# Key and value projections of five head pairs issued as two column tiles of 64

## The chip, the cores and the metric

The kernel runs on all 8 cores of one Trainium2 chip. Each core holds 256 of the 2048 query rows and does the whole network for them, with no exchange between cores. The metric is device microseconds of the slowest core. The profile shows one execution on the slowest core, core 5.

## The reference, cut to what matters

Two layers stand behind each other, each with a cross attention to a context of 1601 rows and a feed-forward part; all have a width of 256. The change lies in the second cross attention:

```python
HIDDEN, HEADS, HEAD_DIM = 256, 16, 64
q = (query @ w_q).reshape(B, Q, HEADS, HEAD_DIM).transpose(0, 2, 1, 3)
k = (key @ w_k).reshape(B, Kl, HEADS, HEAD_DIM).transpose(0, 2, 1, 3)     # key = value = ctx_1024, 1601 rows
v = (value @ w_v).reshape(B, Kl, HEADS, HEAD_DIM).transpose(0, 2, 1, 3)
scores = jnp.einsum('bhqd,bhkd->bhqk', q, k) * HEAD_DIM ** (-0.5)
attn = softmax(scores)
out = jnp.einsum('bhqk,bhkd->bhqd', attn, v)
x = x + tanh(g_xattn[1]) * (out.transpose(0, 2, 1, 3).reshape(B, Q, 1024) @ w_o)
```

In front of it stand the first attention (16 heads of 16) and a small quantised feed-forward; behind it a mixture of 8 experts.

## The kernel before, in words

The instructions of every engine are written out in program order by hand; semaphores tie the engines together, and no scheduler moves anything.

The second attention takes the 16 heads of 64 in 8 pairs, so that a pair fills 128 partitions. `attention(1)` on TensorE loops over the pairs `n`, and in a pair over 13 units `u`, one for each tile of 128 keys (the last tile has 65). A unit issues, in this order: `score` (L1340, L1341: keys by queries for both heads, four products of 256 columns), on some units the denominators (L1375) or the output product of the pair before (L1391), then `chunk` (L1289: a second set of scores, of the next pair, from which VectorE takes the row maxima), then a fill step, then at u = 11 a small product that turns the maxima (L1303), and last `weigh` (L1361).

`weigh` multiplies the values by the exponents. Its weights are 128 rows by 64 columns in fp32, one head each, and the two heads go to output rows 0 to 63 and 64 to 127 of one bank: two column tiles of 64. In the first attention the same line uses four column tiles of 32. The denominators on unit 3 (L1375) have 64 columns as well; the other products of the second attention have more. In the second attention weighs stand on units 0 and 1 and on odd units from 3; the even units from 2 on have none. An fp32 product is two product records in the trace.

A fill step makes a piece of the projections of pair n + 2, one step on each of the units `FSLOTS = (0, 1, 2, 4, 6, 7, 8, 10, 12)`: the queries on unit 0 (`queries1`, L1224), four chunks of keys (`keys1`) on units 1, 2, 4 and 6, and the values (`values1`) on units 7, 8, 10 and 12. Pairs 3 to 7 are made in this way, while pairs 1 to 5 are in the loop; pairs 0 to 2 are made ahead (`AHEAD = 3`). Keys and values go through `split_product`: the context and the weights are each split in two fp16 parts (`CTH`, `CTL`, `W1H`, `W1L`), and a product is the sum of three part products for each half of the 256 contraction rows, six in all:

```python
for i in only or range(len(steps)):
    k, x, y = steps[i]
    last = mm(o, lhs[x](k), rhs[y](k), start=i == 0, stop=i == len(steps) - 1)
```

For keys the weights of the array are 128 columns of `W1H` or `W1L` and 400 or 401 context columns stream past. For values the array holds 128 context columns and 128 weight columns stream past; a step on units 7, 8 and 10 makes four such tiles (24 products), the step on unit 12 the last tile of 65 keys. Every product has its own load of weights in front of it (PEld in the profile). The results go to banks 2 and 6 in turn; `free_fill` makes TensorE wait until ScalarE and VectorE have emptied the bank.

Of the kernel before, what the change touches and what calls it, by code (L numbers as in the profile page):

```python
# [13 lines left out]
P = 128  # L14
NT = TC // P
E = 256
KC = E // P
# [30 lines left out]
def keys(t):  # L48
    return P if t < KT - 1 else KLAST
# [40 lines left out]
def program(nc, a, out):  # L90
# [5 lines left out]
    with es:  # L96
        def sb(name, shape, dt):
            return es.enter_context(nc.sbuf_tensor(name, shape, dt))
# [9 lines left out]
        CTH = sb("CTH", [P, KC, CW], F16)  # L108
        CTL = sb("CTL", [P, KC, CW], F16)
# [7 lines left out]
        W1H = sb("W1H", [P, 2, KC, 1024], F16)  # L117
        W1L = sb("W1L", [P, 2, KC, 1024], F16)
# [180 lines left out]
        AHEAD = 3  # L299
# [20 lines left out]
        def fill_bank(p, step):  # L320
            if p >= AHEAD:
                return FBANK[(FSTEPS * p + 1 + step) % 2]
            return BANK[FIRST_K[p][step] if step < NCH else FIRST_V[NCH * p + step - NCH]]
# [190 lines left out]
        def _(act):  # L514
# [106 lines left out]
            def exponent(l, s):  # L621
                L = LS[l]
                n, u, t, j = L.unit(s)
                kr = keys(t)
                act.wait_ge(scored[l], s + 1)
                if s >= PR:

                    act.wait_ge(pv_done[l], s - PR + 1)
                    if l == 1:
                        bn, _, bt, _ = L.unit(s - PR)  # L630
                        if bt < 2:
                            act.wait_ge(acc_begun, bn + 1)
                        elif bn == L1.iters - 1:
                            act.wait_ge(d_added, bt - 1)
                        else:
                            act.wait_ge(p_added, adds_before(bn, bt) + 1)
                nc.scalar.activation(PB[0:kr, s % PR, :], SBANK[s % 2][0:kr, :], ACT.Exp, scale=L.scale).then_inc(exp_done[l], 1)  # L637
# [493 lines left out]
        def _(pe):  # L1131
            mm = nc.tensor.matmul
            PARTS = ((0, 0), (0, 1), (1, 0))
# [6 lines left out]
            def split_product(o, lhs, rhs, parts=KC, only=None, low_last=False):  # L1140

                steps = [(k, x, y) for k in range(parts) for x, y in PARTS]
                if low_last:
                    steps.sort(key=lambda step: step[2])
                for i in only or range(len(steps)):
                    k, x, y = steps[i]
                    last = mm(o, lhs[x](k), rhs[y](k), start=i == 0, stop=i == len(steps) - 1)  # L1147
                return last

            def turn(src, bank, ready=None):  # L1150

                for i in range(NT):
                    if ready is not None:
                        pe.wait_ge(y_ready, ready + i + 1)
                    for k in range(KC):
                        last = nc.tensor.transpose(bank[:, TC * k + P * i:TC * k + P * i + P], src[:, i, k * P:k * P + P], IDF[:, :])
                return last
# [42 lines left out]
            def keys1(p, c, third=None):  # L1200
                c0, w = CHUNKS[c]
                s = p % RING
                cols = slice(p * P, p * P + P)
                last = split_product(fill_bank(p, c)[:, 0:w], [lambda k, W=W: W[:, 0, k, cols] for W in (W1H, W1L)],
                                     [lambda k, X_=X_: X_[:, k, c0:c0 + w] for X_ in (CTH, CTL)],
                                     only=None if third is None else range(2 * third, 2 * third + 2))
                if third in (None, 2):
                    last.then_inc(kv_k, 1)

            def values1(p, i, tiles=None):  # L1210

                cols = slice(p * P, p * P + P)
                bank = fill_bank(p, NCH + i)
                for t in tiles or range(*VTILES[i]):
                    kr = keys(t)
                    at = P * (t - VTILES[i][0])
                    last = split_product(bank[0:kr, at:at + P], [lambda k, X_=X_: X_[:, k, t * P:t * P + kr] for X_ in (CTH, CTL)],
                                         [lambda k, W=W: W[:, 1, k, cols] for W in (W1H, W1L)])
                    if t == VTILES[i][1] - 1:
                        last.then_inc(kv_v, 1)  # L1220

# [173 lines left out]
            def attention(l):  # L1395
                L = LS[l]
                total = L.iters * L.units
                for n in range(L.iters):
                    for u in range(L.units):
# [9 lines left out]
                        if fills(l, n) and u in FSLOTS:  # L1409
                            step = FSLOTS.index(u)  # L1410
                            free_fill(n + 2, step)
                            if step == 0:
                                queries1(n + 2)
                            elif step <= NCH:
                                keys1(n + 2, step - 1)
                            else:
                                values1(n + 2, step - NCH - 1)
# [4 lines left out]
                        if l == 0 and n == L.iters - 1 and u == FWT_SLOT:  # L1422
                            pe.wait_ge(fw_q, 1)
                            turn(FW, BANK[0]).then_inc(fwt_done, 1)
                        if l == 0 and n == L.iters - 1 and u in K1_SLOTS:
                            if u == min(K1_SLOTS):
                                pe.wait_ge(w1_low, 16)
                            if K1_SLOTS[u] == 3:

                                pe.wait_ge(kv_hi, 2)  # L1430
                                pe.wait_ge(kv_lo, 2)
                            keys1(0, K1_SLOTS[u])
# [5 lines left out]
                if l == 0:  # L1438

                    pe.wait_ge(fwt_evac, 1)  # L1440
                    pe.wait_ge(kv_hi, 2 * NCH)
                    pe.wait_ge(kv_lo, 2 * NCH)
                    for i in range(2):
                        values1(0, i)
# [5 lines left out]
            for s in K0_PARTS[0]:  # L1450
                keys0(s)
            turn(Y, BANK[7], 0).then_inc(yt_done, 1)
            for s in K0_PARTS[1]:
                keys0(s)
# [10 lines left out]
            for c in range(L0.chunks):  # L1465
# [3 lines left out]
                if c % 2 and c // 2 < len(BETWEEN):  # L1469
                    kind, i = BETWEEN[c // 2]  # L1470
# [11 lines left out]
            for kind, i in CHAIN:  # L1482
                if kind == "t":
                    pe.wait_ge(osb_done[0], L0.iters)
                    pe.wait_ge(xd_ready, 1)
                    turn(Y, BANK[5]).then_inc(yt_done, 1)
                    pe.wait_ge(x_added[0], L0.iters + NT - 1)
                    pe.wait_ge(ffb_loaded, 16)
                    for t in range(NT):
                        mm(FFBANK[t][:, 0:E], ONES[0:1, :], FFB_ROW[:, :], start=True, stop=False)  # L1490
                elif kind == "f":
                    pe.wait_ge(yt_evac, 2)
                    for t in range(NT):
                        for k in range(KC):
                            last = mm(FFBANK[t][:, 0:E], YT[:, k, P * t:P * t + P], FWT[:, k, :], start=False, stop=k == KC - 1)
                        last.then_inc(ff_done, 1)
                elif kind == "v":
                    if i >= 3:

                        pe.wait_ge(kv_vout, 9 if i == 9 else i - 2)  # L1500
                    values1(*divmod(i, NCH))
                else:
                    if i == 1:

                        pe.wait_ge(x_added[0], L0.iters + NT - 1)
                    if i >= 2:

                        pe.wait_ge(kv_lo, 2 * (NCH + i - 1))
                    keys1(*divmod(NCH + i, NCH))
# [198 lines left out]
```

## Time and profile before

| what | value |
|---|---|
| median of 2 runs | 425.34 us (424.69 to 425.99) |
| the profiled execution | 425.55 us, span of its slowest core 423.6 us |
| spans of the 8 cores | 421.8 to 423.6 us, granted clock 0.991 to 0.999 |
| TensorE busy | 399.6 us (94% of the span) |
| VectorE, ScalarE, GpSimd busy | 315.9, 254.4, 162.1 us |

The profiled execution is 0.21 us over the median, and 2 us of it lie outside the span. A product's duration in the profile runs from its start to the modelled end of its results, and products overlap; how long a product holds the array is read from the distance between starts.

### The profile page before, as it was taken

How to read it: one execution, taken by the hardware profiler on the slowest of the kernel's cores; microseconds unless marked ns; L12 is line 12 of the kernel's file. 1: busy time of each engine (PE TensorE's matmuls, PEld its weight loads, DVE VectorE, ACT ScalarE, POOL GpSimd, SP SyncE). 2: the span in 40 equal slices, each digit the busy share in tenths (PEclk: the TensorE clock that was granted, in tenths of full speed). 3: DMA queues.
4: the chain of work that ended last, by engine and by line, in shares of the span. 5: the costliest groups of instructions: out<-in, count | busy, mean ns of one | idle time of the engine just before them, and what ended most of it. 6: DMA issues, size and time to landing. Idle time of an engine off the chain costs nothing.

```text
span 423.6 us, 8737 instructions; the slowest of 8 cores (421.8 to 423.6 us)
## 1 busy us (share of the span) xinstructions
PE 399.6 (94%) x3422; PEld 256.2 (60%) x3422; DVE 315.9 (75%) x607; ACT 254.4 (60%) x477; POOL 162.1 (38%) x156
## 2 busy tenths in 40 slices
PE   5988999999999997899999999999999988999997
PEld 5566544444343775555675766757657544588886
DVE  4798798949755778877978889788797889566443
ACT  3664777575788346666756668575775556216442
POOL 1321210079900400458654655537555682000000
PEclk9899999999999999999999999999999999899999
DMA  7958930000000105102113121131111600000000
GB/s 182 207 107 215 271 105 2 2 1 3 2 2 0 40 2 137 42 2 74 31 36 101 39 60 43 40 100 40 51 50 40 171 29 2 2 0 2 2 2 26
DMA packets 14618, 23.93 MB, mean 56 GB/s; under 512 B 1211, under 2 KB 9788, under 8 KB 14564
## 3 DMA queue, kind: packets, MB, share of 16 engines
q1 hardware_dynamic: 14161, 23.09, 20.6%
q8 instruction: 27, 0.44, 0.4%
q10 hardware_dynamic: 416, 0.28, 0.3%
q14 instruction: 14, 0.11, 0.1%
HBM read 17.37 MB, written 0.26 MB: 42 GB/s over the span
## 4 chain that ended last, share of the span: by engine, by line
PE 75%; DVE 12%; ACT 5%; issue 4%; DMA 3%; SPq 0%; POOL 0%; ACTq 0%; DVEq 0%; POOLq 0%
PE bank L1147 24%; PE bank L1361 16%; PE bank L1340 6%; DVE MX L871 6%; PE bank L1341 5%; PE bank L1289 5%; PE bank L1332 3%; ACT PB L637 3%; PE bank L1282 3%; PE bank L1391 3%; DMA U<-ctx_t 2%; PE bank L1138 2%; PE bank L1224 1%; PE bank L1185 1%; PE bank L1326 1%
## 5 line engine op out<-in xcount | busy, mean ns | idle before, releaser
L871 DVE TENSOR_REDUCE MX<-bank 128x1 f32<-128x400 f32 (+1 forms) x256 | 133.3, 565 | 44.7 <-PE bank L1289 30.0
L637 ACT ACTIVATE PB<-bank 128x512 f32<-128x512 f32 (+1 forms) x208 | 120.6, 595 | 61.7 <-PE bank L1341 36.0
L509 POOL TENSOR_TENSOR ACC<-ACC,PB 128x512 f32<-128x512 f32 (+1 forms) x77 | 105.8, 1375 | 68.9 <-ACT PB L637 33.4
L1361 PE MATMUL bank<-PB,U 128*32 128x256 f32 (+2 forms) x520 | 48.0, 391 | 0.1
L1361 PE MATMUL bank<-PB,R 128*64 128x256 f32 (+1 forms) x312 | 43.4, 397 | 0.0
L1340 PE MATMUL bank<-QA,R 128*128 128x256 f16 (+1 forms) x156 | 38.9, 278 | 0.2 <-ACT PB L637 0.2
L1341 PE MATMUL bank<-QB,R 128*128 128x256 f16 (+1 forms) x156 | 38.4, 274 | 0.0
L1147 PE MATMUL bank<-W1H,CTL 128*128 128x128 f16 (+1 forms) x208 | 36.3, 219 | 0.0
L1147 PE MATMUL bank<-W1H,CTH 128*128 128x128 f16 (+1 forms) x208 | 36.3, 219 | 0.0
L1147 PE MATMUL bank<-W1L,CTH 128*128 128x128 f16 (+1 forms) x208 | 36.3, 219 | 0.0
L852 DVE SCALAR_TENSOR_TENSOR R<-bank,R 64x400 f16<-64x400 f32 (+1 forms) x48 | 27.6, 575 | 8.6 <-ACT R L571 7.3
L1282 PE MATMUL bank<-U 109*128 109x400 f16 (+2 forms) x128 | 32.6, 314 | 0.7 <-DVE MX L871 0.5
L1332 PE MATMUL bank<-U 109*128 109x512 f16 (+1 forms) x88 | 32.1, 386 | 0.4
L894 DVE RECIPROCAL REC<-bank 128x64 f32<-128x64 f32 x48 | 24.8, 537 | 10.1 <-PE bank L1371 8.9
L1289 PE MATMUL bank<-R,QA 128*128 128x401 f16 (+1 forms) x96 | 28.9, 335 | 2.5 <-DVE QA L863 1.0
L571 ACT ACTIVATE R<-bank 64x400 f16<-64x400 f32 (+1 forms) x48 | 24.0, 500 | 7.2 <-PE bank L1147 6.1
L1361 PEld LDWEIGHTS bank<-PB,R 128*64 128x64 f32 (+1 forms) x312 | 19.1, 138 | 15.0 <-issue 7.2
L748 ACT ACTIVATE PB<-bank 128x512 f32<-128x512 f32 (+1 forms) x32 | 17.0, 605 | 17.7 <-PE bank L1147 17.7
L1340 PEld LDWEIGHTS bank<-QA,R 128*128 128x128 f16 (+1 forms) x156 | 15.4, 99 | 18.7 <-issue 13.1
L1361 PEld LDWEIGHTS bank<-PB,U 128*32 128x32 f32 (+2 forms) x520 | 14.5, 113 | 19.8 <-issue 13.5
L588 ACT ACTIVATE R<-bank 128x512 f32<-128x512 f32 (+1 forms) x24 | 12.1, 514 | 20.8 <-PE bank L1147 20.8
L451 POOL TENSOR_SCALAR U<-ACC 96x512 f16<-96x512 f32 x6 | 3.8, 636 | 52.8 <-ACT ACC L530 52.8
(194 smaller groups left out, 801.3 us busy)
## 6 DMA issues: line engine op xcount, KB each, us to landing
S<-w SPq DMA_DIRECT2D x14, 512.0 KB, 5.5
R<-R SPq DMA_DIRECT2D x12, 200.1 KB, 3.0
U<-W1H SPq DMA_DIRECT2D x6, 200.1 KB, 4.2
U<-ctx_t SPq DMA_DIRECT2D x3, 400.0 KB, 9.2
R<-wk SPq DMA_DIRECT2D x1, 1024.0 KB, 9.2
R<-wv SPq DMA_DIRECT2D x1, 1024.0 KB, 11.7
WQ<-wq SPq DMA_DIRECT2D x1, 1024.0 KB, 14.4
WO<-wo SPq DMA_DIRECT2D x1, 1024.0 KB, 16.8
```

What stands on the lines that cost most here:

```text
L509: nc.gpsimd.tensor_tensor(out=ACC[0:kr, n % 2, :], in0=ACC[0:kr, n % 2, :], in1=PB[0:kr, s % PR, :], op=ALU.add).then_inc(p_added, 1)
L637: nc.scalar.activation(PB[0:kr, s % PR, :], SBANK[s % 2][0:kr, :], ACT.Exp, scale=L.scale).then_inc(exp_done[l], 1)
L852: nc.vector.scalar_tensor_tensor(out=KAB[s][rows, 1, j, c0:c0 + w], in0=bank[rows, 0:w], scalar=1 / WSCALE, in1=KAB[s][rows, 0, j, c0:c0 + ...
L871: nc.vector.tensor_reduce(MX[:, i, qt, ch:ch + 1], MBANK[l][c % len(MBANK[l])][:, 0:w], axis=AX.X, op=ALU.max).then_inc(mx_reduced[l], 1)
L894: nc.vector.reciprocal(REC[:, at], EBANK[:, at]).then_inc(rec_done[l], 1)
L1147: last = mm(o, lhs[x](k), rhs[y](k), start=i == 0, stop=i == len(steps) - 1)
L1282: last = mm(o[:, after:w], QP[0:TERMS, p, at], KP[0:TERMS, p, c0 + after:c0 + w], start=True, stop=True)
L1289: last = mm(o[:, 0:w], QA[:, s, at], KAB[s][:, 0, j, c0:c0 + w], start=True, stop=True)
L1332: last = mm(o[0:kr, :], KP[0:TERMS, p, kt], QP[0:TERMS, p, :], start=True, stop=True)
L1340: mm(o[0:kr, cols], KAB[r][:, 0, j, kt], QA[:, r, cols], start=True, stop=False)
L1341: last = mm(o[0:kr, cols], KAB[r][:, 1, j, kt], QB[:, r, cols], start=False, stop=True)
L1361: last = mm(OBANK[rows, 0:TC], v, PB[0:kr, s % PR, TC * j:TC * j + TC], start=t == 0, stop=t == KT - 1)
```

## The change

For pairs 3 to 7 the four key chunks, and the value tiles that have all 128 keys, are issued by a new helper, `halves_product`. Each of the six part products becomes two: the left and the right 64 columns of the array's weights, written to output rows 0 to 63 and 64 to 127 of the same bank. The streamed operand is whole in both. The last value tile (65 keys) and pairs 0 to 2 stay as they were. The semaphore is raised by the last of the two.

```diff
+            def halves_product(o, lhs, rhs):
+
+                steps = [(k, x, y) for k in range(KC) for x, y in PARTS]
+                for i, (k, x, y) in enumerate(steps):
+                    for h in range(2):
+                        half = slice(64 * h, 64 * h + 64)
+                        last = mm(o(half), lhs[x](k, half), rhs[y](k), start=i == 0, stop=i == len(steps) - 1)
+                return last
...
+                if p >= AHEAD:
+                    last = halves_product(lambda half: fill_bank(p, c)[half, 0:w],
+                                          [lambda k, half, W=W: W[:, 0, k, p * P + half.start:p * P + half.stop] for W in (W1H, W1L)],
+                                          [lambda k, X_=X_: X_[:, k, c0:c0 + w] for X_ in (CTH, CTL)])
...
+                    if p >= AHEAD and kr == P:
+                        last = halves_product(lambda half: bank[half, at:at + P],
+                                              [lambda k, half, X_=X_: X_[:, k, t * P + half.start:t * P + half.stop] for X_ in (CTH, CTL)],
+                                              [lambda k, W=W: W[:, 1, k, cols] for W in (W1H, W1L)])
```

The rows below give an instruction's line, its operands (output <- inputs) and its output's rows by columns. All later line numbers grow by 19 (L1340 becomes L1359, L1361 becomes L1380), and the halves are issued at L1156.

TensorE, unit 4 of a pair, before: a key chunk between a chunk of maxima scores and the next unit's scores.

```order
L1289 MATMUL bank<-U,QA 128x400
L1147 MATMUL bank<-CTH,W1H 128x400
L1147 MATMUL bank<-CTL,W1H 128x400
L1147 MATMUL bank<-CTH,W1L 128x400
L1147 MATMUL bank<-CTH,W1H 128x400
L1147 MATMUL bank<-CTL,W1H 128x400
L1147 MATMUL bank<-CTH,W1L 128x400
L1340 MATMUL bank<-QA,R 128x256
```

The same place after:

```order
L1308 MATMUL bank<-U,QA 128x400
L1156 MATMUL bank<-CTH,W1H 64x400 x2
L1156 MATMUL bank<-CTL,W1H 64x400 x2
L1156 MATMUL bank<-CTH,W1L 64x400 x2
L1156 MATMUL bank<-CTH,W1H 64x400 x2
L1156 MATMUL bank<-CTL,W1H 64x400 x2
L1156 MATMUL bank<-CTH,W1L 64x400 x2
L1359 MATMUL bank<-QA,R 128x256
```

Nothing moved; six products of 128 output rows became twelve of 64, with products of 128 rows on both sides.

TensorE, unit 7 of the same pair, before: the end of a value step, the weighs of that unit and the next scores.

```order
L1147 MATMUL bank<-W1H,CTH 128x128
L1147 MATMUL bank<-W1L,CTH 128x128
L1147 MATMUL bank<-W1H,CTL 128x128
L1361 MATMUL bank<-PB,R 64x256 x4
L1340 MATMUL bank<-QA,R 128x256
```

The same place after:

```order
L1156 MATMUL bank<-W1H,CTH 64x128 x2
L1156 MATMUL bank<-W1L,CTH 64x128 x2
L1156 MATMUL bank<-W1H,CTL 64x128 x2
L1380 MATMUL bank<-PB,R 64x256 x4
L1359 MATMUL bank<-QA,R 128x256
```

Here the step's products of 64 rows run straight into the weighs, which have 64 rows before and after the change.

## Rows read from the trace of the kernel before

**Rows 1.** The page: busy time of each engine; the chain that ended last.

```profile
PE 399.6 (94%) x3422; PEld 256.2 (60%) x3422; DVE 315.9 (75%) x607; ACT 254.4 (60%) x477; POOL 162.1 (38%) x156
...
PE 75%; DVE 12%; ACT 5%; issue 4%; DMA 3%; SPq 0%; POOL 0%; ACTq 0%; DVEq 0%; POOLq 0%
```

**Rows 2.** The chain that ended last from 210 to 330 us, shares by line.

```profile
by line: PE bank L1147 31.8%; PE bank L1361 24.8%; PE bank L1340 13.4%; PE bank L1289 10.7%; PE bank L1341 10.6%; PE bank L1391 3.7%; PE bank L1224 2.9%; PE bank L1375 1.9%; PE bank L1303 0.5%
```

**Rows 3.** Busy time by stage, one pair: length, PE, PEld, DVE, ACT, POOL, PEclk, DMA.

```profile
222.65:249.46 26.81, 26.81 (x237) 17.84 (x237) 21.95 (x37) 17.90 (x35) 14.96 (x12) 1.00 0.19 56
```

**Rows 4.** Timeline, TensorE: a value step of 24 products; start us, us.

```profile
263.73 0.22 PE L1147 MATMUL bank<-W1H,CTH 128*128 128x128 f16 x1
...
265.01 0.22 PE L1147 MATMUL bank<-W1H,CTL 128*128 128x128 f16 x1
```

**Rows 5.** Timeline, TensorE: the weighs behind it and the next scores.

```profile
265.16 0.44 PE L1361 MATMUL bank<-PB,R 128*64 128x256 f32 x2
...
265.43 0.39 PE L1361 MATMUL bank<-PB,R 128*64 128x256 f32 x2
...
265.65 0.39 PE L1361 MATMUL bank<-PB,R 128*64 128x256 f32 x2
...
265.86 0.39 PE L1361 MATMUL bank<-PB,R 128*64 128x256 f32 x2
...
266.30 0.27 PE L1341 MATMUL bank<-QB,R 128*128 128x256 f16 x1
266.41 0.27 PE L1340 MATMUL bank<-QA,R 128*128 128x256 f16 x1
```

**Rows 6.** View of one line, the weighs: product duration ns min/median/max, first and last start.

```profile
L1361 PE MATMUL bank<-PB,R x312: 377/379/686, 182.3 to 368.8; 128*64 128x256 f32 x144, 65*64 65x256 f32 x12
```

**Rows 7.** Timeline, TensorE: a key chunk of six products, and what follows it.

```profile
261.93 0.33 PE L1147 MATMUL bank<-CTH,W1H 128*128 128x400 f16 x1
...
262.78 0.33 PE L1147 MATMUL bank<-CTH,W1L 128*128 128x400 f16 x1
262.95 0.27 PE L1340 MATMUL bank<-QA,R 128*128 128x256 f16 x1
```

**Rows 8.** Groups by line and shape, weight loads alone: mean ns behind the busy time.

```profile
L1147 PEld LDWEIGHTS bank<-W1H,CTH 128*128 128x128 f16 x192 | 18.8, 98 | 1.0
...
L1361 PEld LDWEIGHTS bank<-PB,R 128*64 128x64 f32 x288 | 17.8, 138 | 13.3 <-issue 5.9 <-ACT PB L637 1.4
...
L1147 PEld LDWEIGHTS bank<-W1H,CTH 128*65 128x65 f16 x16 | 1.8, 112 | 0.0
```

**Rows 9.** Timeline, TensorE: fp32 query products with weights of 128 columns.

```profile
222.65 1.02 PE L1224 MATMUL bank<-YT,WQ 128*128 128x256 f32 x4
```

**Rows 10.** Groups by line and shape, the same products: busy us, mean ns.

```profile
L1224 PE MATMUL bank<-YT,WQ 128*128 128x256 f32 x32 | 8.4, 381 | 0.0
```

**Rows 11.** Timeline, TensorE: fp16 scores straight into an fp32 output product.

```profile
266.52 0.27 PE L1341 MATMUL bank<-QB,R 128*128 128x256 f16 x1
266.63 0.39 PE L1391 MATMUL bank<-WO,OO 128*128 128x256 f32 x1
```

**Rows 12.** Timeline, first attention: weighs in four column tiles of 32.

```profile
61.05 0.41 PE L1361 MATMUL bank<-PB,U 128*32 128x256 f32 x2
...
61.29 0.40 PE L1361 MATMUL bank<-PB,U 128*32 128x256 f32 x4
```

**Rows 13.** Timeline, TensorE: the value tile of 65 keys, first and last of six.

```profile
275.15 0.22 PE L1147 MATMUL bank<-W1H,CTH 128*65 128x128 f16 x1
...
275.43 0.22 PE L1147 MATMUL bank<-W1H,CTL 128*65 128x128 f16 x1
```

**Rows 14.** Timeline, TensorE: twelve router products of 8 columns, and the next product.

```profile
379.02 0.45 PE L1147 MATMUL bank<-RTP,Z 128*128 128x8 f16 x12
379.30 0.12 PEld L1147 LDWEIGHTS bank<-Z,U 128*128 128x128 f16 x2
379.32 0.27 PE L1147 MATMUL bank<-Z,U 128*128 128x256 f16 x1
```

More of the change, by code:

```diff
@@ L1203, in keys1 @@
                 cols = slice(p * P, p * P + P)
-                last = split_product(fill_bank(p, c)[:, 0:w], [lambda k, W=W: W[:, 0, k, cols] for W in (W1H, W1L)],
-                                     [lambda k, X_=X_: X_[:, k, c0:c0 + w] for X_ in (CTH, CTL)],
-                                     only=None if third is None else range(2 * third, 2 * third + 2))
+                if p >= AHEAD:
+                    last = halves_product(lambda half: fill_bank(p, c)[half, 0:w],
+                                          [lambda k, half, W=W: W[:, 0, k, p * P + half.start:p * P + half.stop] for W in (W1H, W1L)],
+                                          [lambda k, X_=X_: X_[:, k, c0:c0 + w] for X_ in (CTH, CTL)])
+                else:
+                    last = split_product(fill_bank(p, c)[:, 0:w], [lambda k, W=W: W[:, 0, k, cols] for W in (W1H, W1L)],
+                                         [lambda k, X_=X_: X_[:, k, c0:c0 + w] for X_ in (CTH, CTL)],
+                                         only=None if third is None else range(2 * third, 2 * third + 2))
                 if third in (None, 2):
@@ L1216, in values1 @@
                     at = P * (t - VTILES[i][0])
-                    last = split_product(bank[0:kr, at:at + P], [lambda k, X_=X_: X_[:, k, t * P:t * P + kr] for X_ in (CTH, CTL)],
-                                         [lambda k, W=W: W[:, 1, k, cols] for W in (W1H, W1L)])
+                    if p >= AHEAD and kr == P:
+                        last = halves_product(lambda half: bank[half, at:at + P],
+                                              [lambda k, half, X_=X_: X_[:, k, t * P + half.start:t * P + half.stop] for X_ in (CTH, CTL)],
+                                              [lambda k, W=W: W[:, 1, k, cols] for W in (W1H, W1L)])
+                    else:
+                        last = split_product(bank[0:kr, at:at + P], [lambda k, X_=X_: X_[:, k, t * P:t * P + kr] for X_ in (CTH, CTL)],
+                                             [lambda k, W=W: W[:, 1, k, cols] for W in (W1H, W1L)])
                     if t == VTILES[i][1] - 1:
```

## The prediction

> **What bounds the kernel now.** I read the page first: TensorE is busy 94% of the span and holds 75% of the chain that ended last [rows 1]. A busy share proves little, so I then took the stage that the change touches. Pairs 1 to 5 of the second attention fill the stretch from 210 to 330 us, and there the chain consists of TensorE lines alone, whose shares add up to 100% [rows 2]. The table by stage agrees: one pair takes 26.81 us and TensorE is busy for all of it, VectorE for 21.95, ScalarE for 17.90 and GpSimd for 14.96, at a granted clock of 1.00, the 2.4 GHz level [rows 3]; the next two pairs read the same within 0.01 us. So TensorE waits for no other engine here. A nanosecond more on TensorE in these pairs is a nanosecond more of the span, and the other engines have 4.9 us or more to spare in each pair, so a delay can't be caught up elsewhere or spread.
>
> What TensorE spends is read from distances between starts. Whole value products start (265.01 - 263.73) / 23 = 0.0557 us apart [rows 4], whole key products (262.78 - 261.93) / 5 = 0.170 us [rows 7]. The difference, 0.114 us for 272 columns, is 0.00042 us a column; 128 columns take 0.0538 us at that rate. So whole products already run within 0.002 us of what streaming their columns takes. The loads of weights in front of them cost nothing: they lie under the product before.
>
> **What the change does to the streaming.** Each whole product becomes a round of two halves that stream the same columns. If both halves of a round run at once, a round takes as long as a whole product; if not, twice as long. The trace has no fp16 product with 64-column weights, but it has the weighs: two column tiles, fp32. Their products stand in twos, four rounds, starting at 265.43, 265.65 and 265.86, 0.215 us apart, and the two of a round start within 0.01 us of each other, since a row of two lasts 0.39 us [rows 5] and one such product 0.379 [rows 6]. Whole fp32 products of the same 256 columns, 0.381 us each, are four in 1.02 us, so (1.02 - 0.38) / 3 = 0.213 us apart [rows 9, 10]. A round of two thus costs what a whole product costs. Four tiles of 32 columns run side by side too: the second round starts at 61.29, the first in effect 0.02 us behind 61.05 (its row of two lasts 0.41 us, not 0.39), which is again some 0.22 us for a round, now of four streams [rows 12]. An fp32 stream moves an element at half the rate of fp16 (0.213 us for 256 columns against 0.11 for the scores' 256 [rows 5]), so four fp32 streams carry as many elements as two fp16 streams need. I take 0 for the streaming. At the good end a round would lose the fixed 0.002 us of a product: 5 pairs x (4 x 6 key rounds + 3 x 24 value rounds) = 480 rounds, -0.9 us. At the bad end the 0.007 us by which the second half lags would add to every round: +3.4 us.
>
> **What it adds: leaving and entering the column tiles.** Between a whole product and a weigh the array stands still. Entering: the last value product starts at 265.01, so the next could start at 265.07. The first weigh round is drawn as 265.16 but lasts 0.05 us longer than the others; counted back from the second round it begins at 265.43 - 0.215 = 265.215 [rows 4, 5]. Lost: 0.145 us. Leaving: the last round starts at 265.86 and could be followed at 266.075. Scores stand 0.11 us apart, so the first score begins in effect at 266.30 - 0.11 = 266.19 [rows 5]. Lost: 0.115 us. Together 0.26 us for each visit to the column tiles, with fp32 weights.
>
 Bounds: 0.26 (the load is no shorter) and 0.21 (all of the 0.05 us is hidden).
>
> How many visits? Seven steps in each of five pairs change, 35 in all. The steps on units 1 and 7 run straight into weighs, which enter the column tiles anyway: 10 visits are only begun earlier, and their first load becomes the shorter one, 10 x -0.026 = -0.26 us. The steps on units 2, 4, 6, 8 and 10 have whole products on both sides: 25 new visits, 25 x 0.234 = +5.85 us. Today such a step costs nothing at its borders: the score behind a key chunk starts 0.17 us after the chunk's last product, as one product follows another [rows 7].
>
> The Trainium skill (TensorEngine Tiling (Array Packing), Overview, Key Properties) says that changing the tiling mode, and not merely the tile, drains TensorE. By that rule an fp16 half drains the array as an fp32 weigh does, and the sum stays as it is; no row here shows an fp16 half, so the rule speaks against the second rival below and can't settle it.
>
> **The rest.** The instruction stream grows by 480 products and as many loads on TensorE and by nothing elsewhere; no DMA, wait or bank moves. ScalarE and VectorE read a key chunk after the last half of a bank, at most 0.01 us later. The pair that takes 26.81 us would take about 27.9; VectorE with 21.95 us is still far from it.
>
> **The sum.** The profiled execution took 425.55 us, 0.21 over the median of 425.34. 425.55 + 5.85 - 0.26 = 431.1; from the median it is 430.9. I forecast 431.0 us. Bounds of this case: 425.55 + 25 x 0.21 - 0.5 - 0.9 = 429.4 below (0.5 for ten first loads hidden whole), 425.55 + 25 x 0.26 + 3.4 = 435.4 above. A measurement of this kernel can tell some 2% (8.5 us) from no change, and 5.6 us is 1.3%.
>
> **Rivals.** First, the feeding of the array decides (slower). A value round has two loads and two products in 0.0557 us, twice the instructions of today. The densest stretch in the trace is the router's: a load and a product in (379.32 - 379.02) / 12 = 0.025 us [rows 14], with the quick 128-column load of 98 ns. A half's load is some 14 ns longer (112 [rows 8]), so if a tile's load and product can't overlap the other tile's, a round takes 2 x 0.039 = 0.078 us: 360 value rounds x 0.022 = +8.0 us, 439 us in all; key rounds of 0.170 us stay hidden. It decides from the point where a round needs more than 0.0557 us. For it: no row has four instructions in so short a time. Against it: both members of a weigh round start within 0.01 us [rows 5], and loads of 65 columns don't slow the last value tile, whose six products still stand (275.43 - 275.15) / 5 = 0.056 us apart [rows 13]. Chance 0.12. The Trainium skill (TensorE: Matmul & The Clock Gate, LDWEIGHTS) gives columns / 1.2 in ns for a load, 53 ns for 64; two such loads taking turns would make an estimate of 107 ns a round and 450 us, a chance within the 0.12, while this case's 65-column row at 112 ns against 98 shows a smaller step.
>
> Second, not slower: the stop belongs to the fp32 weighs and not to the column tiles. All stops that the trace shows lie between 128-column products and fp32 products of 64 or 32 columns. If fp16 halves caused none, nothing but the streaming would change: 425.55 - 0.9 to 425.55 us, about 425. It decides by whether the first half after a whole product starts 0.06 or 0.15 us behind it. Against it: an fp32 product of 128 columns follows an fp16 score after 0.11 us with no stop [rows 11], so the data type alone doesn't stop the array. Chance 0.05.
>
> Third, the change doesn't do what it says: fp16 halves run one after the other. 120 x 0.170 + 360 x 0.0557 = +40.5 us, with the visits 472 us. Against it stand the weighs [rows 5, 12]. Chance 0.05.
>
> **How the numbers follow.** The forecast's case has 0.77, the rivals 0.12, 0.05 and 0.05, 0.01 is left over. The range must hold 0.8: the forecast's bounds reach from 429.4 to 435.4, and runs differ by 0.65 us from their median, so I begin at 428.8 and go up to 437 to take in the milder part of the first rival (a round of 0.07 us). Slower by over 2% (above 433.8): 0.12 + 0.05 and some 0.06 of the forecast's case, 0.23. Faster by over 2%: 0.01. Within 2%: 0.76.
>
> **What the profile after would show.** Pairs 1 to 5 take about 27.9 us each, TensorE busy throughout. Halves stand in twos within 0.01 us, rounds 0.056 us (values) and 0.17 us (keys) apart. Behind a chunk of 400 columns the first half starts some 0.09 us later than a whole product would, and so does the first score behind the last half. On units 1 and 7 the weighs follow the halves without a stop. Value rounds of over 0.06 us would prove me wrong towards the first rival, whole distances at the borders towards the second.

## The result, and the profile after

The changed kernel takes 431.82 us (median of 2 runs, 431.78 to 431.87) against 425.34: 1.0152 of the time before, 95% interval 1.0086 to 1.0219. The profiled execution took 431.87 us, with a span of 430.0 us on core 4.

The page first, the lines that answer to [rows 1]:

```profile
PE 406.3 (94%) x3902; PEld 254.5 (59%) x3902; DVE 315.9 (73%) x607; ACT 255.7 (59%) x477; POOL 160.2 (37%) x156
...
PE 75%; DVE 13%; ACT 6%; issue 4%; DMA 2%; POOL 0%; SPq 0%; ACTq 0%; DVEq 0%; POOLq 0%
```

480 products and 480 loads were added to TensorE and nothing elsewhere. The chain that ended last, by line, from 212 to 336 us, answers to [rows 2]:

```profile
by line: PE bank L1156 32.2%; PE bank L1380 22.9%; PE bank L1359 14.8%; PE bank L1360 10.2%; PE bank L1308 9.8%; PE bank L1410 3.7%; PE bank L1243 2.8%; PE bank L1394 1.9%; PE bank L1147 1.3%; PE bank L1322 0.4%
```

It is TensorE alone again. The table by stage, one pair each (columns as in [rows 3]):

```profile
224.58:252.49 27.91, 27.91 (x333) 17.46 (x333) 21.96 (x37) 18.06 (x35) 14.55 (x12) 1.00 0.19 54
252.49:280.41 27.92, 27.92 (x334) 17.47 (x333) 21.98 (x37) 18.06 (x35) 14.58 (x12) 1.00 0.18 54
```

A pair grew from 26.81 to 27.91 us, 1.10 us, at the same granted clock of 1.00; VectorE works as long as before, ScalarE 0.16 us longer. Five pairs make 5.5 us.

Where in a pair does it arise? The timeline of TensorE around a key chunk on unit 4, which has whole products on both sides (answers to [rows 7]):

```profile
233.73 0.33 PE L1308 MATMUL bank<-R,QA 128*128 128x400 f16 x1
233.99 0.36 PE L1156 MATMUL bank<-CTH,W1H 128*64 128x400 f16 x2
234.19 0.34 PE L1156 MATMUL bank<-CTL,W1H 128*64 128x400 f16 x2
...
234.87 0.34 PE L1156 MATMUL bank<-CTH,W1L 128*64 128x400 f16 x2
235.13 0.28 PE L1359 MATMUL bank<-QA,U 128*128 128x256 f16 x1
235.25 0.27 PE L1360 MATMUL bank<-QB,U 128*128 128x256 f16 x1
```

Each row is a round of two halves. Rounds stand (234.87 - 234.19) / 4 = 0.170 us apart, as whole products did: streaming costs nothing. At the borders the array stops. The chunk in front starts at 233.73 and could be followed at 233.90; the first round starts in effect 0.170 before the second, at 234.02: 0.12 us lost. The last round could be followed at 235.04; the first score starts in effect 0.11 before the second, at 235.14: 0.10 us lost. A visit costs some 0.22 us by these starts, which are rounded to 0.01.

The value step on unit 7, with a weigh behind it (answers to [rows 4, 5]):

```profile
239.60 0.25 PE L1156 MATMUL bank<-W1H,CTH 128*64 128x128 f16 x2
239.68 0.22 PE L1156 MATMUL bank<-W1L,CTH 128*64 128x128 f16 x2
239.73 0.22 PE L1156 MATMUL bank<-W1H,CTL 128*64 128x128 f16 x2
...
240.91 0.22 PE L1156 MATMUL bank<-W1H,CTL 128*64 128x128 f16 x2
240.96 1.03 PE L1380 MATMUL bank<-PB,U 128*64 128x256 f32 x8
241.93 0.28 PE L1359 MATMUL bank<-QA,U 128*128 128x256 f16 x1
```

Value rounds stand (240.91 - 239.68) / 22 = 0.056 us apart, as whole value products did, and the weigh starts 0.05 us behind the last round, where 0.15 us lay before: no stop between halves and weigh.

Of the 6.4 us by which the profiled span grew, 0.8 lie ahead of the first changed instruction. The query products of the first pair start at 195.78 in the profile before and at 196.60 in the one after:

```profile
195.78 1.02 PE L1224 MATMUL bank<-YT,WQ 128*128 128x256 f32 x4
```

```profile
196.60 1.02 PE L1243 MATMUL bank<-YT,WQ 128*128 128x256 f32 x4
```

That start differs between cores of one execution by more than this (195.40 us on core 6 and 197.41 on core 3 of the kernel before), and its median over the eight cores is 195.69 us before and 195.76 after. So these 0.8 us are no effect of the change, and the length of a pair is the better measure in what follows.

### The profile page after: what moved, and what is told of

It reads as the page before. It is cut to its first block, busy times and chain, and to the rows that moved or that the text cites. A ratio compares the mean times of both kernels' runs of the same rounds, so it can differ in the third digit from the quotient of the medians.

```text
span 430.0 us, 9697 instructions; the slowest of 8 cores (427.1 to 430.0 us)
## 1 busy us (share of the span) xinstructions
PE 406.3 (94%) x3902; PEld 254.5 (59%) x3902; DVE 315.9 (73%) x607; ACT 255.7 (59%) x477; POOL 160.2 (37%) x156
## 4 chain that ended last, share of the span: by engine, by line
PE 75%; DVE 13%; ACT 6%; issue 4%; DMA 2%; POOL 0%; SPq 0%; ACTq 0%; DVEq 0%; POOLq 0%
PE bank L1380 16%; PE bank L1147 15%; PE bank L1156 10%; PE bank L1359 7%; DVE MX L871 6%; PE bank L1360 5%; PE bank L1308 5%; PE bank L1351 3%; ACT PB L637 3%; PE bank L1410 3%; PE bank L1301 3%; DMA U<-ctx_t 2%; PE bank L1138 2%; PE bank L1194 1%; PE bank L1243 1%
## 5 line engine op out<-in xcount | busy, mean ns | idle before, releaser
L509 POOL TENSOR_TENSOR ACC<-ACC,PB 128x512 f32<-128x512 f32 (+1 forms) x77 | 103.8, 1349 | 76.5 <-ACT PB L637 41.4
L1380 PE MATMUL bank<-PB,U 128*32 128x256 f32 (+2 forms) x520 | 47.9, 391 | 0.1
L1380 PE MATMUL bank<-PB,R 128*64 128x256 f32 (+1 forms) x312 | 42.6, 392 | 0.0
L1359 PE MATMUL bank<-QA,R 128*128 128x256 f16 (+1 forms) x156 | 39.0, 279 | 0.2 <-ACT PB L637 0.2
L1359 PEld LDWEIGHTS bank<-QA,R 128*128 128x128 f16 (+1 forms) x156 | 15.4, 99 | 21.3 <-issue 14.9
L1380 PEld LDWEIGHTS bank<-PB,R 128*64 128x64 f32 (+1 forms) x312 | 19.3, 137 | 13.6 <-issue 5.7
L1380 PEld LDWEIGHTS bank<-PB,U 128*32 128x32 f32 (+2 forms) x520 | 14.6, 113 | 19.5 <-issue 13.3
L937 DVE TENSOR_TENSOR PB<-PB 128x512 f16<-128x512 f32 x16 | 11.0, 692 | 14.3 <-ACT PB L748 14.3
L1351 PEld LDWEIGHTS bank<-U 109*128 109x128 f16 (+1 forms) x88 | 8.3, 97 | 22.2 <-ACT PB L637 16.7
L426 POOL TENSOR_TENSOR RS<-VE,ROOT 128x2 f32<-128x2 f32 x4 | 3.4, 850 | 48.4 <-DVE VE L768 48.4
```

Source lines behind the costliest of these rows:

```text
L509: nc.gpsimd.tensor_tensor(out=ACC[0:kr, n % 2, :], in0=ACC[0:kr, n % 2, :], in1=PB[0:kr, s % PR, :], op=ALU.add).then_inc(p_added, 1)
L1351: last = mm(o[0:kr, :], KP[0:TERMS, p, kt], QP[0:TERMS, p, :], start=True, stop=True)
L1359: mm(o[0:kr, cols], KAB[r][:, 0, j, kt], QA[:, r, cols], start=True, stop=False)
L1380: last = mm(OBANK[rows, 0:TC], v, PB[0:kr, s % PR, TC * j:TC * j + TC], start=t == 0, stop=t == KT - 1)
```

## The experiments

Three theories were set against each other. Visits: the whole cost is the stop on entering and leaving the column tiles. Rounds: the cost lies in the added instructions, 5.5 us / 480 = 11.5 ns a round. Steps: every changed step costs 5.5 / 35 = 0.158 us wherever it stands.

**Halves beside weighs only.**

```diff
-                if p >= AHEAD:
+                if p >= AHEAD and c == 0:
...
-                    if p >= AHEAD and kr == P:
+                    if p >= AHEAD and kr == P and i == 0:
```

> Halves only where a weigh follows at once: the key chunk on unit 1 and the value step on unit 7 of each pair; the other 25 steps whole. Visits theory (all the cost is the stop on entering and leaving the column tiles, 0.23 us a visit, rounds are free): no new visit, only a shorter first load, so a pair takes 26.81 - 2 x 0.026 = 26.76 us and the kernel 425.1 us. Rounds theory (the 5.5 us lie in the 480 rounds, 11.5 ns each): 150 rounds remain, +1.7 us, a pair takes 27.16 us. Steps theory (each of the 35 changed steps costs the same, 0.158 us, whatever stands beside it): +1.6 us, a pair takes 27.13 us.

Measured 425.78 us, 0.9978 of the kernel before (0.9948 to 1.0008). One pair in the table by stage:

```profile
222.71:249.49 26.78, 26.78 (x268) 17.79 (x268) 21.95 (x37) 17.89 (x35) 14.98 (x12) 1.00 0.19 56
```

Ten of the 35 steps and 150 rounds are halves, and a pair is 0.03 us shorter than with none. Rounds (27.16) and steps (27.13) fall.

**Halves away from weighs only.**

```diff
-                if p >= AHEAD:
+                if p >= AHEAD and c > 0:
...
-                    if p >= AHEAD and kr == P:
+                    if p >= AHEAD and kr == P and i > 0:
```

> The other part: halves only on units 2, 4, 6, 8 and 10, where whole products stand on both sides; units 1 and 7 whole. Visits theory: 25 new visits, a pair takes 26.81 + 5 x 0.234 = 27.98 us, 0.05 more than with all 35 steps changed, and the kernel 431.2 us. Rounds theory: 330 rounds, +3.8 us, a pair takes 27.57 us. Steps theory: 25 of 35 steps, +4.0 us, 27.60 us.

Measured 433.23 us, 1.0155 (1.0123 to 1.0188), and a pair takes what visits said:

```profile
224.94:252.89 27.95, 27.95 (x304) 17.51 (x303) 21.97 (x37) 18.04 (x35) 14.55 (x12) 1.00 0.19 54
```

27.95 - 26.81 = 1.14 us for five visits, 0.228 us each. With ten steps fewer in halves than the changed kernel it is no faster: those ten cost nothing.

**The same steps moved towards the weighs, with halves and, as control, whole.** The two kernels are the changed one and the one before, each with

```diff
-        FSLOTS = (0, 1, 2, 4, 6, 7, 8, 10, 12)
+        FSLOTS = (0, 1, 2, 3, 5, 7, 9, 11, 12)
```

> All 35 steps in halves as in the changed kernel, but the fill steps stand on units 0, 1, 2, 3, 5, 7, 9, 11 and 12. Now the halves on units 1, 3, 5, 7 and 9 run into weighs; those on unit 2 stand alone, and on unit 11 the turning of the maxima (128 columns) stands between halves and weighs. Visits theory: 2 new visits a pair and 5 shorter loads, 26.81 + 2 x 0.234 - 5 x 0.026 = 27.15 us a pair, 1.7 us over the kernel before, 427.0 us. Rounds and steps theories: as in the changed kernel, 27.91 us a pair, 431 us.

> The control to the moved halves: whole products as in the kernel before, fill steps on units 0, 1, 2, 3, 5, 7, 9, 11 and 12. If moving the steps alone does nothing, a pair takes 26.81 us and the kernel 425.3 us; if the move causes waits of its own, it shows here and is taken off the other run.

Measured 436.1 us (1.0241, 1.0214 to 1.0268) with halves and 433.03 us (1.0171, 1.0132 to 1.021) whole: my expectation of 427 missed, and the control says why. The move has its own price. One pair with halves, then one whole:

```profile
225.12:253.68 28.56, 27.89 (x334) 17.79 (x334) 22.46 (x37) 18.02 (x35) 15.35 (x12) 1.00 0.18 53
```

```profile
224.69:252.75 28.06, 27.58 (x237) 17.78 (x237) 22.26 (x37) 18.11 (x35) 15.52 (x12) 1.00 0.18 53
```

TensorE is no longer busy throughout: 0.48 us of the whole version's pair are idle in the records. Part of it stands at the output product, in the timeline of the whole version:

```profile
241.99 0.27 PE L1341 MATMUL bank<-QB,U 128*128 128x256 f16 x1
242.48 1.13 PE L1391 MATMUL bank<-WO,OO 128*128 128x256 f32 x4 [0.22 <-DVE OO L901]
```

VectorE, which keeps its own order of maxima and quotients, delivers the divided output too late. The whole version's pair grew by 1.25 us in all (28.06 - 26.81). The 0.77 us that don't show as idle are stops between products whose drawn durations reach over them: two maxima chunks at 238.62 us stand in one row of 0.74 us, two at 243.45 in one of 0.50. Between the two kernels a pair differs by 0.50 us: 0.31 of busy time (27.89 - 27.58), where two visits less five shorter loads make 0.34 by the visits theory, and 0.19 of idle time (28.56 - 27.89 against 28.06 - 27.58). So the difference agrees with the visits theory but, with waits in both kernels, doesn't prove it; as a way to save the visits the move failed.

**All left halves, then all right halves.**

```diff
-                for i, (k, x, y) in enumerate(steps):
-                    for h in range(2):
-                        half = slice(64 * h, 64 * h + 64)
+                for h in range(2):
+                    half = slice(64 * h, 64 * h + 64)
+                    for i, (k, x, y) in enumerate(steps):
```

> The changed kernel, but the six products of the left half come first in the program and those of the right half behind them, instead of taking turns. If the two column tiles draw their products from the queue independently of each other, the halves still run side by side: a pair takes 27.93 us as in the changed kernel, 432 us in all. If products start in program order, a left and a right product overlap only where the sixes meet: a key chunk takes 11 slots of 0.170 us instead of 6, a value step 41 slots of 0.056 us instead of 24, which makes 20 x 0.85 + 15 x 0.95 = 31 us more, 34 us a pair and 463 us in all.

Measured 441.46 us, 1.035 (1.0292 to 1.0409): between the two expectations, and neither was right. One pair takes 1.85 us more than with turns:

```profile
226.78:256.54 29.76, 29.76 (x334) 19.26 (x334) 20.99 (x36) 18.12 (x35) 14.98 (x12) 1.00 0.18 50
```

The timeline of TensorE in a key chunk, with the weigh of unit 1 behind it:

```profile
229.63 0.36 PE L1156 MATMUL bank<-CTH,W1H 128*64 128x401 f16 x1
229.83 0.33 PE L1156 MATMUL bank<-CTL,W1H 128*64 128x401 f16 x1
230.00 0.33 PE L1156 MATMUL bank<-CTH,W1L 128*64 128x401 f16 x1
230.00 0.50 PE L1156 MATMUL bank<-CTH,W1H 128*64 128x401 f16 x2
...
230.68 0.38 PE L1380 MATMUL bank<-PB,R 65*64 65x256 f32 x1
230.71 0.33 PE L1156 MATMUL bank<-CTL,W1H 128*64 128x401 f16 x1
230.88 0.33 PE L1156 MATMUL bank<-CTH,W1L 128*64 128x401 f16 x1
```

The first two left halves run alone. With the third, at 230.00, the first right half starts, although it stands fourth behind it in the program, and from there on the halves run in twos. At the end the left tile goes on to the first product of the weigh (230.68) before the last two right halves start, which stand ahead of it in the program. So each tile takes its products in order, and the two tiles are independent, but TensorE reaches only some way ahead: here the first right half passed the three left ones that stand between. A key chunk takes 8 slots where turns take 6 and strict order would take 11. The Trainium skill (TensorE: Matmul & The Clock Gate, Part 3, The mechanism) says that products start and end strictly in program order; with two column tiles, starts here do not (230.68 ahead of 230.71 and 230.88).

**Left, left, right, right.**

```diff
-                for i, (k, x, y) in enumerate(steps):
-                    for h in range(2):
+                for i0 in range(0, len(steps), 2):
+                    for h, i in [(h, i) for h in range(2) for i in (i0, i0 + 1)]:
                         half = slice(64 * h, 64 * h + 64)
+                        k, x, y = steps[i]
```

> The changed kernel with the halves in the order left, left, right, right instead of in turns. In the run with all left halves first, the first right half started together with the third left one, with five instructions of the left tile still ahead of it. If that is the reach of TensorE's queue, two products ahead are within it: a pair takes 27.93 us as with turns, 432 us in all. If products of one tile hold up the other's, a round of two takes three slots instead of two: 60 key rounds x 0.170 + 180 value rounds x 0.056 = 20 us more, 452 us.

Measured 432.86 us, 1.0158 (1.0137 to 1.0179), and one pair as with turns:

```profile
225.75:253.69 27.94, 27.94 (x334) 17.57 (x333) 21.98 (x37) 18.05 (x35) 14.55 (x12) 1.00 0.19 54
```

Two products are within the reach. That the halves run side by side thus doesn't depend on strict turns, but on the other tile's product being near.

**One visit less: denominators beside the weighs.** The theory also says what to do with the kernel before, whose denominators (L1375) are a visit of their own:

```diff
-                        if n and u == L.den_at:
+                        if n and u == L.den_at and l == 0:
                             denominators(l, n - 1)
...
+                        if n and u == L.den_at and l == 1:
+                            denominators(l, n - 1)
                         for v in L.weighed(s):
                             weigh(l, v)
```

> The kernel before, whole products, with one edit: the denominators (two fp32 products of 64 columns on unit 3 of a pair) move behind the chunk of maxima scores, directly in front of the weighs of the same unit. Visits theory: one visit less in each of 7 pairs, 7 x -0.26 = -1.8 us, a pair takes 26.55 us and the kernel 423.5 us. Rival (the stop is hidden under something else, or VectorE, which reads the denominators 0.4 us later, makes TensorE wait for its result at the output product): no change, 26.8 us a pair.

Measured 423.46 us, 0.9922 (0.9896 to 0.9948). A pair:

```profile
224.82:251.37 26.55, 26.55 (x237) 17.92 (x237) 21.78 (x37) 17.88 (x35) 14.96 (x12) 1.00 0.18 56
```

26.55 is the expected length to the hundredth. The timeline shows the weighs straight behind the denominators:

```profile
231.36 0.33 PE L1289 MATMUL bank<-R,QA 128*128 128x400 f16 x1
231.62 0.65 PE L1375 MATMUL bank<-ACC,ONES 128*64 128x256 f32 x4
232.10 1.03 PE L1361 MATMUL bank<-PB,U 128*64 128x256 f32 x8
```

It beats both kernels, and its edit leaves all products as they are. The seven pairs account for 7 x 0.26 = 1.8 us of the difference between the medians (426.68 against 423.46 in this comparison, 3.2 us). The rest was not foreseen and stands in the last pair. In the kernel before, TensorE waits there for the divided output, and on core 5, the slowest, its granted clock then falls to the 1.2 GHz level: scores follow each other after 0.21 us instead of 0.11. The timeline, and the table by stage from 360 to 375 us (the clock is the number before the last two):

```profile
360.99 1.64 PE L1391 MATMUL bank<-WO,OO 128*128 128x256 f32 x4 [2.14 <-DVE OO L901]
362.41 0.42 PE L1340 MATMUL bank<-QA,R 128*128 128x256 f16 x1
362.63 0.42 PE L1341 MATMUL bank<-QB,R 128*128 128x256 f16 x1
```

```profile
360.00:375.00 15.00, 13.96 (x94) 9.81 (x95) 10.17 (x23) 2.66 (x5) 0.25 (x1) 0.89 0.00 1
```

With the denominators moved, this wait is 1.05 us (another of 1.13 us stands earlier in that pair, in front of the denominators), and the clock stays up:

```profile
361.20 1.13 PE L1391 MATMUL bank<-WO,OO 128*128 128x256 f32 x4 [1.05 <-DVE OO L901]
362.17 0.27 PE L1340 MATMUL bank<-QA,R 128*128 128x256 f16 x1
362.28 0.27 PE L1341 MATMUL bank<-QB,R 128*128 128x256 f16 x1
```

```profile
360.00:375.00 15.00, 13.90 (x109) 10.58 (x108) 11.14 (x27) 3.26 (x6) 0.70 (x1) 1.00 0.00 1
```

In the profiled executions the clock falls at this place on three cores of the kernel before (2, 5 and 7) and on four of the changed one (0, 1, 2 and 4), the slowest core among them in both, and on no core of the kernel with moved denominators. From the query products of pair 5 to the end the three cores take 120.3 to 120.6 us, the other five 118.3 to 119.1, so the fall costs some 1.5 us. If the other executions are like the profiled ones, that and the 1.8 us make up the 3.2. All eight cores of the kernel before have the long wait; why the clock falls on three of them alone isn't shown.

**Fewer, larger groups of weighs.** Four kernels carried this further. In the first, weighs of the second attention stand on units 0, 5 and 9 and those of the first attention come four at a time, in `weighed` (the weighs left over behind the last pair are adapted to it):

```diff
+        if self.n == 0 and u > LAG:
+            return range(s - 5, s - 1) if u % 4 == 1 else range(0)
+        if self.n == 1:
+            if u == 0 and n:
+                return range(start - 5, start)
+            return range(s - 5, s - 1) if u in (5, 9) else range(0)
```

> The kernel before, whole products, but weighs in larger groups: in the second attention on units 0, 5 and 9 only (five, four and four key tiles) instead of seven units, in the first attention four at a time instead of two. Visits theory: 31 visits of 0.26 us less in the second attention, a pair takes 26.81 - 4 x 0.26 = 25.77 us, and 24 visits of 0.23 us less in the first; -8.1 - 5.5 = -13.6 us, 411.7 us, if TensorE stays the bound. Rival (exponents wait for a free buffer among the 8, since their buffers come free later, or VectorE's maxima can't keep up): the gain is eaten by waits, between 415 and 425 us.

The second adds the moved denominators:

> Both edits on the kernel before: weighs in groups of four and five, and the denominators behind the chunk on unit 3. In the second attention unit 3 then has no weighs, so the denominators remain a visit of their own and move only by one chunk: Visits theory: no gain beside the groups alone, 25.77 us a pair, 412 us. If the later place of the denominators itself brings something, it shows as a difference to the groups alone.

Measured 435.72 us (1.0216, 1.017 to 1.0263) and 435.81 us (1.0221, 1.0185 to 1.0257): slower. The rival's waits came, and they cost more than the 415 to 425 us that it left room for; moving the denominators as well changes nothing. One pair of the first of them:

```profile
225.41:253.67 28.26, 26.34 (x237) 18.19 (x237) 21.82 (x37) 17.97 (x35) 14.96 (x11) 1.00 0.19 53
```

Its waits of TensorE from 200 to 340 us (total us, times, longest):

```profile
PE bank L1397 <- DVE OO L907: 4.4, 5, 1.0
PE bank L1346 <- issue: 3.5, 5, 0.7
PE bank L1153 <- DVE QA L869: 1.7, 5, 0.4
```

9.6 us in five pairs, 1.9 us a pair, which is the idle share of 28.26 - 26.34. Four visits fewer were paid for with waits, most of them for VectorE: the output product waits for the quotient, a key chunk for the query remainder that frees its bank. What released the scores at L1346 isn't shown, nor where the other 0.57 us stand by which the busy time of 26.34 exceeds the expected pair of 25.77. The loss is one of the second attention: the query products of pair 1 start at 196.67 us, against 195.69 before (medians over the cores), no more than such starts differ between executions, while each pair takes 1.45 us more. But the 5.5 us that the theory promised ahead of that point, for the first attention, didn't come in that start either.

Two smaller steps show the same at its beginning. With the denominators moved, the weigh of the last key tile goes from unit 1 to unit 0:

```diff
+        if self.n == 1 and u <= 1:
+            return range(start - 3, start) if n and u == 0 else range(0)
```

> The kernel with the denominators beside the weighs of unit 3, and one visit less again: the weigh of a pair's last key tile moves from unit 1 to unit 0, where two weighs stand already. Visits theory: another 0.26 us a pair less, 26.59 - 0.26 = 26.33 us, and some 7 x 0.26 = 1.8 us less in all: 421.6 us. Rival (as with the weighs in fours, VectorE and the exponents can't follow, so TensorE waits at the output product or at the next scores): 26.6 us a pair or more, 423.5 us or more.

Measured 424.44 us, 0.9954 (0.9937 to 0.9971), not 421.6. A pair takes 26.81 us, and the timeline names the place, unit 2:

```profile
229.82 0.33 PE L1291 MATMUL bank<-R,QA 128*128 128x401 f16 x1
230.50 0.33 PE L1149 MATMUL bank<-CTH,W1H 128*128 128x400 f16 x1 [0.35 <-DVE QA L865]
```

The key chunk could follow at 229.99 and starts at 230.50: 0.51 us for the bank that VectorE empties. The weigh on unit 1 had covered that; 0.26 us were saved and 0.51 spent. That the kernel is still faster than the one before, with a pair of the same length, comes from outside pairs 1 to 5: in the last pair of its profiled execution the clock falls on no core either. With this edit beside those two there are four visits a pair:

```diff
+        if self.n == 1 and u > 3:
+            return range(s - 5, s - 1) if u in (7, 11) else range(0)
```

> As the run before it, but weighs of the second attention only on units 0 (three key tiles), 3 (two, with the denominators), 7 and 11 (four each): four visits a pair less than the kernel before. Their buffers come free before an exponent needs them. Visits theory: 26.81 - 4 x 0.26 = 25.77 us a pair, 418 us. Rival (units without weighs are too short for VectorE's maxima, which stand in the same order): TensorE waits for VectorE and a pair takes 26.5 us or more.

Measured 426.46 us, 1.0002 (0.9983 to 1.0022), not 418, and 27.35 us a pair; TensorE waits on unit 7, between two chunks of maxima scores, for VectorE to read the first:

```profile
236.28 0.33 PE L1293 MATMUL bank<-R,QA 128*128 128x400 f16 x1
237.28 0.34 PE L1293 MATMUL bank<-R,QA 128*128 128x400 f16 x1 [0.67 <-DVE MX L875]
```

The equal time hides five pairs of 0.54 us more each, 2.7 us in all: the clock stays up in the last pair here too, and the last two pairs, which weren't taken apart, make up the rest.

## Why the prediction came out as it did

**The bound.** Right: TensorE is busy for all of a pair's 27.91 us, no wait appeared in the five pairs, and VectorE's time stayed (21.95 to 21.96 us).

**The streaming.** Right: 0.170 and 0.056 us a round against 0.170 and 0.0557. The halves of a round start within 0.01 us.

**The visit.** I had taken 0.234 us; the timeline gives 0.22 and the run with halves away from weighs 0.228. Behind a chunk the first half starts 0.09 us later than a whole product would (233.99 against 233.90), and the first score 0.09 later behind the last half (235.13 against 235.04), as forecast. The part that was worked out indirectly, the first load of fp16 halves, can be seen now: the first round of the value step starts 0.08 us ahead of the second, where rounds stand 0.056 apart, so some 0.024 us of it show, as much as I had left of the weighs' 0.05. Loads of 64 fp16 columns last 110 ns (before, 65 columns: 112 [rows 8]):

```profile
L1156 PEld LDWEIGHTS bank<-W1H,CTL 128*64 128x64 f16 x240 | 13.6, 110 | 0.0
```

**The count of visits.** Right, and shown on the chip by the two halves of the change: 25 steps alone cost 1.14 us a pair, the ten beside weighs -0.03.

**The sum.** Five pairs by 1.118 us was my working, 1.10 was measured: 5.6 against 5.5 us. The median moved by 6.5; in the profiled executions what exceeds 5.5 stands almost all ahead of the changed pairs, where nothing was changed. Two runs of each kernel don't settle such a microsecond: in the later comparisons the kernel before has medians of 426.25 to 426.68 us, 0.9 to 1.3 above the 425.34 that I started from. So 431.0 against 431.82 says little by itself; the length of a pair is what bears the sum out. The result lies inside the range, and the interval separates the change from none, though it is under 2%.

**The rivals.** Feeding decides: fallen, since value rounds stay at 0.056 us with four instructions in them. The prediction's estimate for loads that take turns, 107 ns a round, falls with it. No stop for fp16: fallen; the stops are there, 0.12 and 0.10 us, as the Trainium skill's rule on a change of the tiling mode has it (TensorEngine Tiling (Array Packing), Tiling Modes, Key Properties). Halves one after the other: fallen for products in turns.

What I did get wrong lies behind the prediction: with the moved halves, the weighs in fours, the weigh on unit 0 and the four visits a pair I took a saved visit for saved time. Where TensorE waited for nobody a visit more cost its full price, but a visit less paid only as far as VectorE had slack at that very unit. And the sums counted pairs alone, so they missed the 1.5 us that hang on the clock in the last pair.

## What to carry to other kernels

Splitting products whose weights fill all 128 columns into two column tiles gained nothing in streaming here, and each place where the array changes between whole products and column tiles cost: 0.22 to 0.23 us with fp16 weights, 0.26 with fp32, for going in and coming out. Count those places, put work in column tiles side by side, and read from the timeline whether the work between was covering another engine before taking it away. An experiment that moves work needs a control that moves it without the change under test. And where the time of a kernel moves by more than its changed stage, look at the granted clock of the other stages, core by core.

## What the runs showed of the hardware

In these runs two column tiles took their products independently, but within a reach: with six products of one tile ahead of six of the other, the second tile began with the first one's third product, 0.37 us after its first (229.63 to 230.00), and a product of the left tile started 0.2 us ahead of one that stands earlier in the program (230.68 against 230.88). With two and two the reach sufficed and nothing was lost (27.94 us a pair against 27.91). I had expected either full independence or program order.

In the last pair, behind a wait of TensorE of 2.14 us, the granted clock fell to the 1.2 GHz level on three of the eight cores of the kernel before, at a price of some 1.5 us; where the wait at that place was 1.05 us, with the denominators moved, it fell on none.
